# Gated scan and mixture-of-experts block: first tile's down products in float32r, low parts of the up weights by ScalarE and an accumulating DMA

**Trace summary.** How to read it: one execution, slowest core, us unless ns; L and a number is a source line. 1 busy time by engine, 2 the same in 40 slices (tenths; PEclk the granted TensorE clock), 3 DMA queues, 4 the chain that set the end, 5 groups by cost and what they waited for, 6 DMA issues and landing times.

```text
span 104.9 us, 1270 instructions; the slowest of 8 cores (103.4 to 104.9 us)
## 1 busy us (share of the span) xinstructions
PE 91.1 (87%) x400; PEld 70.8 (67%) x400; DVE 74.1 (71%) x173; ACT 50.8 (48%) x99; POOL 13.6 (13%) x28
## 2 busy tenths in 40 slices
PE   0689715979999999999999999999995899999970
PEld 0669604946559355499963654999983799998840
DVE  5538899997946999999992794898699624541220
ACT  4587761558807966975450579812940202151000
POOL 3104100334030233300200010002003000200000
PEclk9999998599888888888888888888888888888888
DMA  3899999996000000002000000200000002000002
GB/s 93 148 286 304 322 322 316 321 346 241 0 0 0 3 0 0 0 0 100 0 0 6 0 0 0 94 6 0 0 0 0 3 6 100 0 0 0 0 0 100
DMA packets 2876, 8.18 MB, mean 78 GB/s; under 512 B 347, under 2 KB 502, under 8 KB 2870
## 3 DMA queue, kind: packets, MB, share of 16 engines
q1 hardware_dynamic: 2834, 8.09, 24.7%
q10 hardware_dynamic: 36, 0.01, 0.0%
HBM read 7.04 MB, written 1.05 MB: 77 GB/s over the span
## 4 chain that ended last, share of the span: by engine, by line
PE 52%; DVE 32%; DMA 6%; issue 3%; POOL 1%; ACT 1%; SPq 1%; DVEq 0%; ACTq 0%
PE up_ps L345 9%; PE down_ps L276 8%; DVE wd_lo L713 6%; DMA xs<-x 6%; PE down_ps L304 5%; PE down_ps L295 5%; PE down_ps L298 5%; DVE wu_lo L718 3%; DVE nd L631 3%; DVE nd L640 3%; PE up_ps L361 3%; PE up_ps L352 3%; PE up_ps L356 3%; PE hT_ps L315 3%; PE up_ps L218 2%
## 5 line engine op out<-in xcount | busy, mean ns | idle before, releaser
L345 PE MATMUL up_ps<-wu_raw,h_all 128*128 128x512 f32 x36 | 20.0, 699 | 0.0
L345 PEld LDWEIGHTS up_ps<-wu_raw,h_all 128*128 128x128 f32 x36 | 7.7, 223 | 7.3 <-issue 7.3
L218 PE MATMUL up_ps<-sm 128*128 128x128 f32 x58 | 9.0, 322 | 3.7 <-DMA sm<-smalls 3.7
L218 PEld LDWEIGHTS up_ps<-sm 128*128 128x128 f32 x58 | 8.6, 235 | 3.7 <-DMA sm<-smalls 3.7
L631 DVE TENSOR_TENSOR_SCAN nd<-decay_row,nd 128x516 f32<-128x516 f32 x8 | 9.8, 1230 | 0.5 <-ACT nd L427 0.4
L295 PE MATMUL down_ps<-wd_hi,n_hi 128*128 128x384 f32 (+1 forms) x36 | 9.8, 399 | 0.0
L276 PE MATMUL down_ps<-wd_raw,n_all 128*128 128x384 f32 (+1 forms) x24 | 9.1, 528 | 0.6 <-ACT n_all L444 0.6
L304 PE MATMUL down_ps<-wd_lo,n_hi 128*128 128x384 f32 (+1 forms) x36 | 9.5, 378 | 0.0
L462 ACT ACTIVATE act_h<-down_ps 128x384 f32<-128x384 f32 x12 | 5.8, 486 | 6.6 <-PE down_ps L263 6.3
L728 DVE TENSOR_TENSOR act_h<-act_h,share 128x384 f32<-128x384 f32 x12 | 6.5, 556 | 3.1 <-ACT act_h L462 2.6
L298 PE MATMUL down_ps<-wd_hi,n_lo 128*128 128x384 f32 (+1 forms) x36 | 8.7, 369 | 0.0
(11 more groups left out here) (95 smaller groups left out, 164.7 us busy)
## 6 DMA issues: line engine op xcount, KB each, us to landing
wu_raw<-w_up SPq DMA_DIRECT2D x3, 768.0 KB, 15.3
wd_raw<-w_down SPq DMA_DIRECT2D x2, 768.0 KB, 10.9
xs<-x SPq DMA_DIRECT2D x4, 256.0 KB, 5.8
cv<-ctx SPq DMA_DIRECT2D x4, 256.0 KB, 8.1
out<-xs SPq DMA_DIRECT2D x4, 256.0 KB, 2.0
wd_raw<-w_down SPq DMA_DIRECT2D x1, 784.0 KB, 7.8
bu_raw<-bias_up SPq DMA_DIRECT2D x1, 128.0 KB, 13.9
sm<-smalls SPq DMA_DIRECT2D x1, 73.0 KB, 2.5
```

The lines of the kernel that those rows point to most:

```text
L218: nc.tensor.matmul(up_ps[:, 0:P], ident, ident, start=True, stop=True)
L345: last = nc.tensor.matmul(up_ps[:, :], h_all[:, i, :], wu_raw[:, i, :], start=(i == 0), stop=(i == NH - 1))
```

**Starting point.**

- time, median of three runs: 107.13 us (106.68 to 107.14)
- the profiled execution's own time: 106.64 us
- its span, slowest of eight cores: 104.9 us (103.4 to 104.9)
- TensorE busy: 91.1 us, 87%
- VectorE busy: 74.1 us, 71%
- ScalarE busy: 50.8 us, 48%
- GpSimd busy: 13.6 us, 13%
- share of the chain that ended last: PE 52%, DVE 32%, DMA 6%

**Reference program.**

```python
# x, ctx: (16, 256, 512)
def step(carry, kv_t):                       # per channel, over 256 steps
    aa, bb, pp = carry
    ww = u + kt
    q = max(pp, ww); e1 = exp(pp - q); e2 = exp(ww - q)
    y_t = (e1 * aa + e2 * vt) / (e1 * bb + e2)
    ...                                      # carry decays by w = -exp(time_decay)
x = x + tanh(g_xattn) * wkv(time_decay, time_first, layernorm(x), ctx)
n = layernorm(x)
logits = n @ gate_w.T                        # 8 experts, top 2, softmax of the two
down = einsum('td,ebd->teb', n, wd) + bd     # 8 experts, 128 wide
h = gelu(down) * combine[:, :, None]
out = einsum('teb,edb->td', h, wu) + combine @ bu + gelu(n @ ws_d.T + bs_d) @ ws_u.T + bs_u
x = x + tanh(g_ffn) * out
```

**Modification.** The first tile's down products of groups 0 and 1 are made in three float32r passes, with the order high 0, high 1, low 0, low 1; group 2 stays float32, from a copy made by norm_whole, with the first transpose of h in its middle. So the weights' high and low parts of groups 0 and 1 are made earlier (ScalarE, VectorE), and the first tile gets its own n_hi and n_lo. VectorE no longer makes the low parts of the up weights: ScalarE writes the negated weights, rounded to float32r, into wu_lo, and a DMA queued by GpSimd adds the raw weights onto it, 768 KB for each of three groups. The multiplications of ctx for tiles 2 and 3 move from GpSimd to VectorE, and that of bd_lo from VectorE to GpSimd. The front of tile t + 1 is transposed, scanned and divided during tile t; before, tile 2's was transposed in tile 0 and tile 3's in tile 1. Quotients are taken in two halves for tiles 0 to 2. In the split up products the low by high pass comes before the high by low pass. There are 26 and 4 filler products at the start instead of 20 and 5, and the loads are queued as x0, small, ctx0, x1, ctx1, bias, down 0, x2, down 1, down 2, ctx2, up 0 to 2, bias, x3, ctx3.

```diff
-            def down_first(g):
+            def down_plain(t, g):
                 acc = down_ps[:, g, 0:GROUP[g]]
                 pe.wait_ge(wd_in[g], 16)
-                if g == 1:
-                    pe.wait_ge(x1_done, 1)
+                pe.wait_ge(n_all_done, 1)
                 for c in range(NC):
-                    pe.wait_ge(n_all_done, c // 2 + 1)
-                    if g == 2:
-                        pe.wait_ge(n_all_done, 2)
+                    if c == NC // 2:
+                        transpose_h(t, 0)
                     nc.tensor.matmul(acc, n_all[:, c, :], wd_at(wd_raw, g, c), start=(c == 0), stop=False)
-                pe.wait_ge(bd_done, 32)
-                pe.wait_ge(pm_done, 2)
                 add_bias(g)
-            def down(t, g):
+            def down_high(t, g):
                 acc = down_ps[:, g, 0:GROUP[g]]
-                pe.wait_ge(gelu_done, NG * (t - 1) + g + 1)
-                if g == 0:
-                    pe.wait_ge(n_hi_done, t)
+                if t >= 1:
+                    pe.wait_ge(gelu_done, NG * (t - 1) + g + 1)
+                if g == 0 and t >= 1:
                     pe.wait_ge(gate_step, GS * (t - 1) + 1)
                 if g == 1:
                     pe.wait_ge(x1_done, t + 1)
                 if g == 2:
-                    pe.wait_ge(n_lo_done, t)
-                if t == 1:
+                    pe.wait_ge(n_lo_done, t + 1)
+                if t < 2:
                     pe.wait_ge(wd_hi_done, 2 * g + 2)
                 for c in range(NC):
+                    pe.wait_ge(n_hi_done, parts_to(t, c // 2 if len(PARTS[t]) > 1 else 0))
                     nc.tensor.matmul(acc, n_hi[:, c, :], wd_at(wd_hi, g, c), start=(c == 0), stop=False)
-                pe.wait_ge(n_lo_done, t)
+            def down_low(t, g):
+                acc = down_ps[:, g, 0:GROUP[g]]
+                pe.wait_ge(n_lo_done, t + 1)
                 for c in range(NC):
                     nc.tensor.matmul(acc, n_lo[:, c, :], wd_at(wd_hi, g, c), start=False, stop=False)
                 for c in range(NC):
-                    if g == NG - 1 and c == NC // 2:
+                    if t >= 1 and g == NG - 1 and c == NC // 2:
                         transpose_h(t, 0)
-                    if t == 1:
+                    if t < 2:
                         pe.wait_ge(wd_lo_done, NC * g + c + 1)
                     nc.tensor.matmul(acc, n_hi[:, c, :], wd_at(wd_lo, g, c), start=False, stop=False)
+                if t == 0 and g == 0:
+                    pe.wait_ge(bd_done, 32)
+                    pe.wait_ge(pm_done, 2)
                 add_bias(g)
...
+                if t == SPLIT_UP:
+                    pe.wait_ge(wu_hi_done, PER_G * (g + 1))
                 for i in at:
-                    if t == SPLIT_UP:
-                        pe.wait_ge(wu_hi_done, i + 1)
                     nc.tensor.matmul(up_ps[:, :], h_hi[:, i, :], wu_hi[:, i, :], start=(i == 0), stop=False)
+                pe.wait_ge(h_lo_done, low_to(t, g))
                 for i in at:
-                    if t == SPLIT_UP:
-                        pe.wait_ge(wu_lo_done, i + 1)
-                    nc.tensor.matmul(up_ps[:, :], h_hi[:, i, :], wu_lo[:, i, :], start=False, stop=False)
+                    nc.tensor.matmul(up_ps[:, :], h_lo[:, i, :], wu_hi[:, i, :], start=False, stop=False)
                 if g == NG - 1:
                     add_shares(t)
-                pe.wait_ge(h_lo_done, low_to(t, g))
+                if t == SPLIT_UP:
+                    pe.wait_ge(wu_lo_done[g], 16)
                 for i in at:
-                    last = nc.tensor.matmul(up_ps[:, :], h_lo[:, i, :], wu_hi[:, i, :], start=False,
+                    last = nc.tensor.matmul(up_ps[:, :], h_hi[:, i, :], wu_lo[:, i, :], start=False,
                                             stop=(i == NH - 1))
                 last.then_inc(up_done, 1)
...
             keep_warm(4)
             transpose_first()
-            keep_warm(20)
+            keep_warm(26)
             transpose_y(0)
             transpose_front(1, 0)
             transpose_front(1, 1)
-            keep_warm(5)
+            keep_warm(4)
             transpose_normed(0)
-            for g in range(NG):
-                down_first(g)
-            transpose_front(2, 0)
-            transpose_front(2, 1)
-            transpose_h(0, 0)
-            transpose_y(1)
+            down_high(0, 0)
+            down_high(0, 1)
+            down_low(0, 0)
+            down_low(0, 1)
+            down_plain(0, 2)
             transpose_h(0, 1)
-            up(0, 0)
+            for i in range(PER_G):
+                up_plain(0, i)
             transpose_shares(0)
             transpose_h(0, 2)
-            up(0, 1)
+            up_plain(0, 3)
+            up_plain(0, 4)
+            transpose_y(1)
+            for i in range(5, 8):
+                up_plain(0, i)
             transpose_normed(1)
-            up(0, 2)
+            up_plain(0, 8)
             for t in range(1, NT):
                 for g in range(NG):
-                    if t == 1 and g == 1:
-                        transpose_front(3, 0)
-                        transpose_front(3, 1)
-                    down(t, g)
+                    if g == 1 and t + 1 < NT:
+                        transpose_front(t + 1, 0)
+                        transpose_front(t + 1, 1)
+                    down_high(t, g)
+                    down_low(t, g)
                 transpose_h(t, 1)
-                if t == NT - 2:
+                if t < SPLIT_UP:
+                    for i in range(PER_G):
+                        up_plain(t, i)
+                    transpose_shares(t)
+                    transpose_h(t, 2)
+                    up_plain(t, 3)
+                    up_plain(t, 4)
                     transpose_y(t + 1)
-                up(t, 0)
-                if t < NT - 2:
-                    transpose_y(t + 1)
-                transpose_shares(t)
-                transpose_h(t, 2)
-                up(t, 1)
-                if t + 1 < NT:
+                    for i in range(5, 8):
+                        up_plain(t, i)
                     transpose_normed(t + 1)
-                up(t, 2)
+                    up_plain(t, 8)
+                else:
+                    up(t, 0)
+                    transpose_shares(t)
+                    transpose_h(t, 2)
+                    if t + 1 < NT:
+                        transpose_y(t + 1)
+                    up(t, 1)
+                    if t + 1 < NT:
+                        transpose_normed(t + 1)
+                    up(t, 2)
...
+            def norm_whole():
+                act.wait_ge(n_lo_done, 1)
+                nc.scalar.activation(n_all[:, :, :].rearrange("p c n -> p (c n)"), down_ps[:, 2, :],
+                                     ACT.Copy).then_inc(n_all_done, 1)
...
+            def up_negate(i):
+                act.wait_ge(wu_in[i // PER_G], 16)
+                nc.scalar.activation(wu_lo[:, i, :], wu_raw[:, i, :], ACT.Copy, scale=-1.0).then_inc(wu_neg_done, 1)
...
+            norm_hi(0)
+            nc.scalar.preload_act_table_set(GELU_TANH)
+            norm_whole()
+            up_high(0)
+            up_high(1)
+            gelu(0, 0)
+            gate_tanh(0)
+            gelu(0, 1)
+            up_high(2)
+            h_out(0, 0)
+            up_negate(0)
+            gelu(0, 2)
+            nc.scalar.preload_act_table_set(LN_EXP)
...
+            norm_hi(2)
+            up_high(6)
+            up_high(7)
+            gelu(2, 0)
+            gate_tanh(2)
+            scan_copy(3, 0)
+            scan_copy(3, 1)
+            up_high(8)
+            gelu(2, 1)
+            h_out(2, 0)
+            for i in range(6, NH):
+                up_negate(i)
+            gelu(2, 2)
+            nc.scalar.preload_act_table_set(LN_EXP)
+            h_out(2, 1)
+            reciprocals(3, 0)
+            shares_copy(2)
+            h_out(2, 2)
+            nc.scalar.preload_act_table_set(GELU_TANH)
...
+            down_low(0, 0)
+            down_low(0, 1)
+            norm_lo(0)
+            down_low(0, 2)
+            down_low(0, 3)
+            for c in range(NC):
+                down_low(1, c)
+            routing(0)
             carry(1)
-            merge1(2)
             scan(1, 0)
-            present(1, 0)
-            scan(1, 1)
-            shift1(2)
-            present(1, 1)
-            routing(0)
-            quotient(1, 0)
             shares(0)
             scale(0, 0)
+            present(1, 0)
             scale(0, 1)
+            scan(1, 1)
+            present(1, 1)
             scale(0, 2)
...
             scale(1, 0)
+            scan(2, 0)
+            present(2, 0)
+            scale(1, 1)
+            scan(2, 1)
+            present(2, 1)
+            scale(1, 2)
+            measure1(3)
+            merge1(3)
             quotient(2, 0)
-            scale(1, 1)
-            carry(3)
-            scan(3, 0)
-            scale(1, 2)
```

(249 more changed lines are left out.)

53 lines of the change are left out of this document (15 added, 38 removed).

**Forecast.** The prediction took TensorE's remaining work plus its waits for VectorE, from the first tile's transposed normalised rows on, as the time. It summed 107.13 - 1.5 + 1.7 - 1.0 + 2.2 = 108.5 us, range 105.2 to 110.3.

**After the run.** Run time went up by 4.0%.

| | before | after |
|---|---|---|
| time, median | 106.91 us (106.59 to 107.14) | 110.91 us (110.65 to 111.03) |
| ratio | | 1.040, 95% interval 1.036 to 1.043 |
| span of the profiled execution | 104.9 us | 109.1 us |
| TensorE busy | 91.1 us | 92.8 us |
| VectorE busy | 74.1 us | 70.9 us |

The change made the kernel 4.0 us slower. VectorE has 3.2 us less to do, and TensorE waits longer for it all the same. These are the slices of the page after: how busy TensorE was, by fortieths of the span, and the clock that was granted to it.

A forecast was written before the change was run, and what follows sets the result against it.

The forecast's parts named there:

- The third tile: Third tile: y transposes 4 to 6 us later, chain behind about 3.3 us shorter; net loss about 2.2 us.
- The later start: Third tile: transpose_y(3) runs 4 to 6 us later within the tile, after scans, present steps and the quotient.
- The chain behind: Third tile, behind transpose_y(3): about 3.3 us shorter, without 1.81 us and more of low parts.
- ScalarE's negations ahead of the last gelu: Third tile: three negations, about 0.62 us each, ahead of gelu(2, 2), the table load and the reciprocals.
- The accumulating DMAs: DMAs of 768 KB have most of a tile to land, except the last; priced at zero.
- The first tile: First tile: two groups in float32r save 1.5 us; waiting for VectorE in the third group costs 1.7 us.
- The second tile: Second tile: low parts and quotients that delayed TensorE are spread better, 1.0 us gained.
- The rival: First and third tiles: VectorE keeps ahead of TensorE, only savings remain, about 105.2 us; chance of faster 0.30.

**Why the prediction was wrong.**

The prediction gave 108.5 us with a range of 105.2 to 110.3; the kernel took 110.91 us, 4.0 us more than before. The direction and the place were right: slower, by the third tile. The size was wrong, and so were the forecasts for two smaller places, the second tile and the head of the kernel.

**The main cause.** The front of the last tile is scanned and divided while the third tile's back runs, instead of a tile earlier. In the third tile the y transposes (which turn the last tile's quotient to rows) then wait 3.5 us for a scan, a present step, the reciprocals and the quotient, and TensorE's products up to the fourth tile stand behind them. Moving that front alone into the kernel before, with the low parts of the up weights made on VectorE a tile earlier to fill its place, and the first tile, GpSimd's products and the rest left as they were, made it 3.5 us slower (111.09 against 107.57 us). The whole change was 3.5 us slower on a like chip (111.04 against 107.52 us). In both kernels the y transposes also stand behind the third tile's first up products, and no run separated that order from the late scan. Nor was the first tile's change, or the move of the multiplications of ctx to VectorE, run alone.

**The third tile was priced at +2.2 us and cost +5.5 us.** This is the step that failed. It was the difference of two terms: the y transposes 4 to 6 us later within the tile, and the chain behind them 3.3 us shorter. By these terms the net is 0.7 to 2.7 us, so even the upper end is half of what was measured.

1. The later start, put at 4 to 6 us, measured 7.8 us. The y transposes started 8.5 us into the tile before (74.38 less 65.85 us) and 16.4 us into it after (80.97 less 64.60 us). About 4.0 us of the 7.8 is TensorE's own work that now stands ahead of them: the eight front transposes (1.05 us), the first three blocks of up products (2.4 us) and two groups of small transposes (0.5 us). Another 3.7 us is waiting, nearly all of it for the quotient. The forecast listed the scans, the present steps and the negations, but did not follow them in order to the quotient. VectorE's second scan stands behind the low part of h, which waits for ScalarE's copy of what TensorE has just transposed. So with the late front alone the scan starts 9.6 us into the tile, and the present step (0.9 us), the reciprocals (1.3 us) and the quotient (2.1 us) follow it one by one to 15.4 us. The negations on ScalarE add the last 1.0 us.
2. The chain behind, put at 3.3 us shorter, was 2.4 us shorter: 10.75 us before (74.38 to 85.13), 8.39 us after (80.97 to 89.36). The 3.3 us was read from VectorE's low parts of the up weights, which take 3.7 us of that chain, but TensorE waited for norm behind them for only 1.6 us: with these low parts off VectorE and nothing else moved, the tile was 1.8 us shorter (17.5 against 19.3 us). The rest of the shortening is the 2.9 us of products and small transposes that moved ahead, and against it stand 2.1 us by which products got longer. For these the forecast had no term: TensorE idled 3.5 us, and in the 5 us behind it the granted clock was 0.50, with 1.28 us for a pass of three products instead of 0.79 us. That level of 0.50 is 1.2 GHz, half of the full 2.4 GHz. The Trainium skill, "TensorE: Matmul & The Clock Gate", Part 1, says that a throttled clock is the default and that activity releases it; the trace agrees, 0.81 while the engine was kept busy and 0.50 behind the idle stretch.

Set against TensorE's own time the tile adds up so: 1.05 us of front transposes that used to run a tile earlier, 2.1 us more of waiting (3.7 less 1.6), and 2.1 us of longer products, 5.2 of the 5.5 us. The low clock is still not worth its 2.1 us: with filler products in the wait, which kept the clock at 0.81 on the slowest core, the tile was 0.8 us shorter there and the kernel took 110.73 us, 0.3 us less and not clear of the spread. TensorE then waited 1.2 us for norm instead.

**ScalarE's negations ahead of the last gelu** were named as part of that delay. They are: with those three moved into an earlier gap the kernel took 110.06 us, 0.9 to 1.0 us less. They are the smaller part.

**The accumulating DMAs at zero.** Right. With them left out (the low parts then stay the negated weights) the kernel took 110.96 us, and they landed 5.6 us after their issue (median of three), the last one ahead of its use. By themselves the negations and DMAs even take 1.8 us off the kernel before (105.74 against 107.52 us), because the wait of 1.6 us for norm behind VectorE's low parts is gone. The forecast had this gain inside the third tile's sum only.

**The first tile: 1.5 us gained by float32r, 1.7 us lost waiting.** The 1.5 us does not follow from the forecast's own figures: three passes of 0.79 us instead of 2.87 us are 0.5 us a group, 1.0 us for two. Measured, the two groups take 4.8 us after (21.11 to 25.89) and took 5.9 us before (22.10 to 27.97), 1.1 us less. The waits are 0.7 us for VectorE ahead of the first h transposes and 0.4 us for norm, 1.1 us more than before. So these terms cancel, about as the forecast had it. What it left out is that the front transposes (1.05 us) leave this tile; the tile took 21.95 us against 22.52 us, 0.6 us less. About 0.5 us the other way was not broken down, and no run did this part alone.

**The second tile: 1.0 us gained.** It lost 0.3 us (21.54 against 21.23 us). The forecast took it that low parts and quotients delayed TensorE there, but the trace of the kernel before shows no wait of TensorE in this tile; the changed kernel has one, 0.4 us for norm.

**The head.** The first down product comes 1.0 us earlier on the slowest core, and the forecast had no term for it. In the kernel before, the granted clock was 0.50 in the eighth slice, just where TensorE ran its last five filler products (ten passes) in 2.34 us; the changed kernel, with six fillers more ahead of that place, kept the full clock and ran its last four (eight passes) in 1.06 us. No run changed the fillers alone, so how much of the 1.0 us is theirs stays open.

**The rival, 105.2 us if VectorE keeps ahead of TensorE.** It fell by the order of the work, not by VectorE's load: VectorE was busy only 14.5 of the third tile's 24.8 us. It idled 1.6 us just ahead of its second scan, behind a low part of h that waited for ScalarE's copy, and its quotient waited for reciprocals on ScalarE. An engine with 40% of its time free was still the one that TensorE waited for. Whether the scan put ahead of that low part would win the time back was not tried.

**What to carry to other kernels.**

When a stage is moved later in a pipelined order, follow each in-order engine up to its last dependent step and give that step a distance from the start of the tile it now lives in; then add up TensorE's own work to the same point. The difference is the wait, and busy shares say nothing of it. The work that moved in (here 1.05 us of front transposes) is a cost of its own.

Work taken off an engine pays only what the waiting engine waited for it: 5.7 us off VectorE were worth 1.8 us here, because the wait behind them was 1.6 us. Test such a part alone, for the gain was there in the kernel before and could not be seen in the whole change.

When a wait lowers the clock, price that by what the chain behind it allows, not by the longer products: products 2.1 us longer cost 0.8 us on the slowest core and 0.3 us of the kernel's time at best.

**What the runs showed of the hardware.**

An accumulating DMA of 768 KB from SBUF to SBUF landed 5.6 us after its issue (5.7 us in the kernel with these DMAs alone; both are medians of three), and GpSimd spent 0.9 to 1.05 us on queuing one. The quotient's three VectorE products took 0.69 us each while such a DMA was under way (the DMA engines were 97% busy from 77.00 to 80.97 us), as in the kernel before without it. The Trainium skill, "DMA: Bandwidth & Descriptors", section "SWDGE vs HWDGE vs iDMA", ties accumulation during a DMA to GpSimd's queue; here all three are queued there, and no run tried another engine.

The granted clock of a stretch stood at one of three values: 1.00, 0.81 and 0.50. The 0.50 came after TensorE had idled, 3.5 us in the changed kernel, and it cost less than it lengthened the products, as told above. Once a core of the first chip had gone from 1.00 to 0.81, near 25 us, it did not return to 1.00 within the execution. Cores of one die can differ in this: in one execution of the kernel with the negations ahead, cores 0 and 1 ran at a mean of 0.983 and cores 2 and 3 of the same die at 0.847. The Trainium skill, "TensorE: Matmul & The Clock Gate", Part 1, says that a peak-current limit takes a whole die to 13/16 of 2.4 GHz once three of its cores run dense products; the 0.81 agrees with the level, the difference within a die does not agree with the extent, and the measurement decides.
